# V and the running sums made pair by pair inside attention, and kept on chip

## The diff under test

V and the running sums are no longer made in the prologue. For each pair of heads one unit of work makes v of the pair (8 tiles of tokens, each three matmuls of 128 columns) in a score buffer of PSUM, ScalarE writes its high part and VectorE its rest straight in the slot that the products read; another unit makes the pair's running sums, which ScalarE copies to C. The DRAM copy of v is gone. q and k are stored once each, as rows of 2 KB, and a pair's load reads them twice: 16 transfers of 16 rows for a pair, where there were 7 transfers of 64 or 128 rows. Encoder keys are stored beside the keys, encoder values stay on chip and their products use 64 rows. The attention weights are loaded and split in three parts (q and k; v; output), projections start with the first quarter of the tokens, and the q and k store of both sequences is in SyncE's queue. GpSimd's split of the first expert weights is cut around the clearing of the two slots. The loops of attention over pairs are written out.

```diff
+SEQ = [("values", 0, None)]
+for _n in range(NP):
+    for _k in range(NU):
+        SEQ.append(("scores", _n, _k))
+        if _k == 3:
+            SEQ.append(("sums", _n, None))
+        if _k == 6 and _n + 1 < NP:
+            SEQ.append(("values", _n + 1, None))
...
+            def store_rows(b, name):
...
+                for s in range(2):
+                    sp.dma_start(dst[b, s, part, :, :, at[s]:at[s] + N], plain[name][64 * s:64 * s + 64, b]).then_inc(stacked[b], 16)
...
             def load(n, hf):
...
+                b, p = n // PAIRS, n % PAIRS
+                rows = slice(FD * (p // 2), FD * (p // 2 + 1))
+                for s in range(2):
+                    for r in range(4):
+                        at = slice(64 * s + FD * r, 64 * s + FD * (r + 1))
+                        sp.dma_start(qS[hf][at, :], sQ[b, s, r % 2, rows, p % 2, :]).then_inc(slot[hf], 16)
+                        sp.dma_start(kS[hf][at, (N + ENC) * s:(N + ENC) * (s + 1)], sK[b, s, r // 2, rows, p % 2, :])                          .then_inc(slot[hf], 16)
...
+            store_batch(0)
+            sp.wait_ge(slot_zeroed, 1)
+            sp.wait_ge(stacked[0], 16 * 8)
+            sp.wait_ge(enc_stored[0], 16 * 4)
+            load(0, 0)
+            store_batch(1)
+            sp.wait_ge(slot_zeroed, 2)
+            load(1, 1)
...
+            for n in range(2, NP):
+                sp.wait_ge(av_done, NU * (n - 1))
+                load(n, n % 2)
...
+            def values_hi(i, n):
+
+                if n < 2:
+                    act.wait_ge(slot_columns, n + 1)
+                else:
+                    act.wait_ge(av_done, NU * (n - 1))
+                act.wait_ge(s_ready, i + 1)
+                nc.scalar.activation(v_at[n % 2][:, :, :, 0:HD], Sb[i % S_BUFS].rearrange("p (t s e) -> p t s e", t=BT, s=2),
+                                     ACT.Copy).then_inc(v_hi, 1)
...
+            def values_lo(i, n):
+
+                v.wait_ge(v_hi, n + 1)
+                nc.vector.tensor_tensor(v_at[n % 2][:, :, :, HD + 1:2 * HD + 1], Sb[i % S_BUFS].rearrange("p (t s e) -> p t s e", t=BT, s=2),
+                                        v_at[n % 2][:, :, :, 0:HD], ALU.subtract).then_inc(v_lo, 1)
...
+            def bank_free(i):
+
+                kind, n, kk = SEQ[i - S_BUFS]
+                if kind == "scores":
+                    pe.wait_ge(sq_done, NU * n + kk + 1)
+                elif kind == "sums":
+                    pe.wait_ge(c_out, n + 1)
+                else:
+                    pe.wait_ge(v_lo, n + 1)
+
+            def values(i, n):
+
+                b, p = n // PAIRS, n % PAIRS
+                w = slice(V0 + P * p, V0 + P * (p + 1))
+                for t in range(BT):
+                    at = slice(N * b + P * t, N * b + P * (t + 1))
+                    last = three(Sb[i % S_BUFS][:, P * t:P * (t + 1)], hh[:, at], hl[:, at], wah[:, w], wal[:, w])
                 last.then_inc(s_ready, 1)
...
+            for i in range(LAG):
+                issue(i)
+            for i, (kind, n, kk) in enumerate(SEQ):
+                if i + LAG < len(SEQ):
+                    issue(i + LAG)
+                if kind == "scores":
+                    weighted(n, kk)
```

More of the change, by code:

```diff
@@ L186, in adaln_block @@
         T_TOK, T_DUMP = T_SLOT + NS, T_SLOT + NS + TILES
-        kenc_sb = hTf[:, 0:N].bitcast(F16).rearrange("p (b c s g t) -> p b c s g t", b=B, c=2, s=2, g=2)
-        kenc = [[[kenc_sb[:, b, part, s] for s in range(2)] for part in range(2)] for b in range(B)]
+        cums = [late(Cf, 1040 + 1024 * b, [N], F32) for b in range(B)]
+        ffs2 = late(Cf, 4 * 1040, [E * PF], F32)
+        plain = {n_: late(Cf, 8 * 1040 + 2048 * i, [B, 2, N], F16) for i, n_ in enumerate(("qh", "ql", "kh", "kl"))}
+        kencp = vst[:].rearrange("p i a v -> p (i a v)")[:, 0:512].rearrange("p (b c g t) -> p b c g t", b=B, c=2, g=2)
         vencst = sb("vencst", [P, B, PAIRS, VW], F16)
@@ L391, in part_at, with count_column @@
         def part_at(name, c, g):
[L393 to L414, removed]
+            return plain[name][:, c // 2, g, 512 * (c % 2):512 * (c % 2 + 1)]
+        def count_column(n):
+            return C[:, n, :, :, HD], hc[:, :, None].to_broadcast([P, BT, 2])
         block = ctx.enter_context(nc.Block())
@@ L447, in store_encoder_values @@
[L447 to L450, removed]
-            def load(n, hf):
[L454 to L489, removed]
@@ new lines, in store_batch @@
+            def store_batch(b):
+                sp.wait_ge(prj_out, 8 * (b + 1))
+                for name in ("qh", "ql", "kh", "kl"):
+                    store_rows(b, name)
+                sp.wait_ge(enc_lo, 2 * (b + 1))
+                store_encoder_keys(b)
+            store_batch(0)
[5 more added lines that the diff above has]
+            sp.wait_ge(slot_zeroed, 2)
@@ L493, in _ @@
+            load(1, 1)
+            sp.wait_ge(stacked[1], 16 * 8)
+            sp.wait_ge(enc_stored[1], 16 * 4)
             sp.dma_start(tab, tables).then_inc(ld_tab, 16)
             sp.dma_start(wm2, wmod[:, 3 * D:5 * D]).then_inc(ld_wm2, 16)
[L495 to L498, removed]
+            for n in range(2, NP):
+                sp.wait_ge(av_done, NU * (n - 1))
+                load(n, n % 2)
@@ L518, in _ @@
         def _(gp):
[L519 to L523, removed]
+            gp.memset(vencst[:, :, :, HD:HD + 1], 1.0)
+            gp.memset(vencst[:, :, :, VW - 1:VW], 0.0)
             gp.memset(sqb[:], SQ_BIAS).then_inc(setup_done, 1)
@@ new lines, in _, with projections_hi, encoder_hi @@
+            weights_hi(ld_wo, O0, WA)
+            act.wait_ge(setup_done, 1)
+            def projections_hi(c):
+                for u in range(4):
+                    act.wait_ge(prj_ps, c * 4 + (u + 1))
+                    nc.scalar.activation(part_at(("qh", "kh")[u // 2], c, u % 2), ps[:, 4 + u, :], ACT.Copy).then_inc(prj_hi, 1)
+            def encoder_hi(b):
+                act.wait_ge(enc_ps, 2 * b + 1)
+                nc.scalar.activation(kencp[:, b, 0], ps[:, 2 * b, 0:128].rearrange("p (g t) -> p g t", g=2), ACT.Copy).then_inc(enc_hi, 1)
+                act.wait_ge(enc_ps, 2 * b + 2)
+                for s in range(2):
+                    last = nc.scalar.activation(vencst[64 * s:64 * s + 64, b, :, 0:HD],
+                                                ps[64 * s:64 * s + 64, 2 * b + 1, :].rearrange("p (a e) -> p a e", e=HD), ACT.Copy)
+                last.then_inc(enc_hi, 1)
@@ new lines, in _ @@
+            for b in range(B):
+                projections_hi(2 * b)
+                encoder_hi(b)
+                projections_hi(2 * b + 1)
+            def values_hi(i, n):
[6 more added lines that the diff above has]
+                                     ACT.Copy).then_inc(v_hi, 1)
@@ new lines, in sums, with square @@
+            def sums(i, n):
+                if n == 4:
+                    act.wait_ge(ff_split, 3)
+                if n == PAIRS:
+                    for b in range(B):
+                        act.wait_ge(stacked[b], 16 * 8)
+                act.wait_ge(s_ready, i + 1)
+                nc.scalar.activation(C[:, n, :, :, 0:HD], Sb[i % S_BUFS].rearrange("p (t s e) -> p t s e", t=BT, s=2),
+                                     ACT.Copy).then_inc(c_out, 1)
+            def square(i, g):
+                act.wait_ge(s_ready, i + 1)
+                if g >= A_BUFS:
+                    act.wait_ge(av_done, g + 1 - A_BUFS)
+                nc.scalar.activation(A32[g % A_BUFS], Sb[i % S_BUFS], ACT.Square, bias=sqb[:, 0:1], scale=SQ_SCALE).then_inc(sq_done, 1)
@@ L886, in _ @@
-            last.then_inc(v_columns, 1)
-            v.sem_inc(v_out, 2)
-            with v.Fori(0, TILES // 4) as it:
-                for i in range(V_BUFS):
-                    for half in range(2):
-                        v.wait_ge(v_hi, it * 8 + (2 * i + half + 1))
-                        pair = v_st[i][:, 4 * half:4 * half + 4]
-                        nc.vector.tensor_tensor(pair[:, :, :, HD + 1:2 * HD + 1],
-                                                ps[:, half, :].rearrange("p (a s e) -> p a s e", a=4, s=2),
-                                                pair[:, :, :, 0:HD], ALU.subtract).then_inc(v_out, 1)
@@ L900, in _ @@
+            values_lo(0, 0)
+            for b in range(B):
+                v.wait_ge(chi_done, b + 1)
+                nc.vector.scalar_tensor_tensor(out=cl[:, N * b:N * b + N], in0=cums[b], scalar=0.5,
+                                               in1=ch[:, N * b:N * b + N], op0=ALU.mult, op1=ALU.subtract).then_inc(clo_done, 1)
+            v.wait_ge(wa_lo, 3)
             link(nc.vector.tensor_scalar(gtmp, gate[:], 0.0, 2.0, ALU.is_ge, ALU.mult))
@@ L927, in _ @@
             v.sem_inc(y_free, 4)
-            with v.Fori(0, NP // PI) as it:
-                for k in range(IU):
-                    low(it, k)
-                    if k >= 2 and (k - 2) % NU in DONE_AFTER:
```

(128 more changed lines are left out.)

307 lines of the change are left out of this document (123 added, 184 removed).

## The program it belongs to

```python
# x: (2, 1024, 128); h = layernorm(x) * (1 + ca) + sa
def taylor_exp(x):
    x2 = (x[..., :, None] * x[..., None, :]).reshape(*x.shape[:-1], FD * FD) / R2
    return jnp.concatenate([jnp.ones_like(x[..., :1]), x / RRD, x2 / RD], axis=-1)
q, k, v = ...                      # projections of h: 16 heads of 16, 16 and 64
x_enc = x[:, :ENC]                 # the first 64 tokens of h
k_enc, v_enc = ...                 # their projections with other weights
A_qk = jnp.tril(jnp.einsum('bhnd,bhmd->bhnm', q_f, k_f))      # q_f = taylor_exp(q) ...
y1 = jnp.einsum('bhnm,bhme->bhne', A_qk, v)
y2 = jnp.einsum('bhnm,bhme->bhne', jnp.einsum('bhnd,bhmd->bhnm', q_f, k_enc_f), v_enc)
k_state = k_enc_f.sum(axis=2, keepdims=True) + jnp.cumsum(k_f, axis=2)
z = 1.0 / ((q_f * k_state).sum(axis=-1) + EPS)
out = (y1 + y2) * z[..., None]     # then @ Wout.T, the gate and the residual
```

## Where the time went without the edit

| | |
|---|---|
| time, median of 3 runs | 679.94 us (679.46 to 680.88) |
| the profiled execution | 680.02 us, span 678.3 us |
| busy in the span | TensorE 444.8 us, VectorE 450.9, ScalarE 325.8, GpSimd 389.7 |
| DMA | 54.40 MB, mean 80 GB/s |
| mean granted TensorE clock | 0.859 of full speed |

### Profiler output for the unedited kernel

How to read it: one execution, slowest core, us unless ns; L and a number is a source line. 1 busy time by engine, 2 the same in 40 slices (tenths; PEclk the granted TensorE clock), 3 DMA queues, 4 the chain that set the end, 5 groups by cost and what they waited for, 6 DMA issues and landing times.

```text
span 678.3 us, 18967 instructions
## 1 busy us (share of the span) xinstructions
PE 444.8 (66%) x6780; PEld 326.7 (48%) x6781; DVE 450.9 (66%) x663; ACT 325.8 (48%) x483; POOL 389.7 (57%) x348
## 2 busy tenths in 40 slices
PE   4358002976888788878888885676331778797770
PEld 3123001324666566656656664666321556566650
DVE  6985001338999699979999999777777233243335
ACT  3456002657667567757776663464340333342333
POOL 0597301007999499949996996565201775575440
PEclk9579555989999799989998999898755698797895
DMA  8306835899322222222222210000020110111105
GB/s 298 156 3 162 183 132 154 183 180 200 91 70 68 70 68 69 68 70 69 68 69 68 80 58 2 1 0 1 1 63 4 50 50 31 35 51 32 30 34 185
DMA packets 50545, 54.40 MB, mean 80 GB/s; under 512 B 14258, under 2 KB 40242, under 8 KB 50100
## 3 DMA queue, kind: packets, MB, share of 16 engines
q1 hardware_dynamic: 43572, 44.04, 23.8%
q0 software_dynamic: 6912, 9.46, 5.6%
HBM read 30.78 MB, written 22.68 MB: 79 GB/s over the span
## 4 chain that ended last, share of the span: by engine, by line
PE 39%; DVE 22%; issue 13%; SPq 11%; DMA 7%; ACT 6%; POOL 1%; DVEq 1%; ACTq 0%; POOLq 0%
DVE arena L917 9%; PE ps L1220 6%; SPq L413 6%; PE ps L1232 5%; PE ps L1233 4%; PE ps L1234 4%; ACT arena L736 4%; PE ps L1140 4%; DVE arena L956 3%; SPq L445 3%; PE ps L1390 2%; DMA scratch_v<-vst 2%; PE ps L1142 2%; PE ps L1141 2%; PE ps L1367 2%
## 5 line engine op out<-in xcount | busy, mean ns | idle before, releaser
L917 DVE TENSOR_TENSOR arena<-arena 128x1024 f16<-128x1024 f32 x112 | 194.4, 1770 | 14.8 <-ACT arena L736 9.6
L736 ACT ACTIVATE arena<-ps,sqb 128x1024 f32<-128x1024 f32 x128 | 138.5, 1114 | 73.7 <-PE ps L1220 35.9
L1232 PE MATMUL ps<-arena 128*128 128x65 f16 x1152 | 123.1, 195 | 36.6 <-DVE arena L917 34.7
L1232 PEld LDWEIGHTS ps<-arena 128*128 128x128 bf16 x1152 | 108.5, 98 | 70.4 <-DVE arena L917 60.2
L1233 PE MATMUL ps<-arena 128*128 128x64 f16 x1152 | 122.8, 197 | 0.0
L1234 PE MATMUL ps<-arena 128*128 128x65 f16 x1152 | 122.3, 194 | 0.0
L568 POOL TENSOR_SCALAR_AFFINE_SELECT arena<-arena 128x256 f32<-128x256 f32 (+2 forms) x112 | 99.6, 917 | 18.2 <-ACT arena L736 17.8
L1233 PEld LDWEIGHTS ps<-arena 128*128 128x128 bf16 x1152 | 109.1, 99 | 1.4 <-issue 1.1
L1234 PEld LDWEIGHTS ps<-arena 128*128 128x128 f16 x1152 | 109.2, 101 | 0.0
L1220 PE MATMUL ps<-arena 128*128 128x512 f16 (+3 forms) x416 | 97.4, 335 | 10.5 <-issue 7.1
L770 ACT ACTIVATE arena<-ps,b1s 128x128 f32<-128x128 f32 x160 | 45.6, 368 | 100.2 <-PE ps L1142 98.6
(11 more groups left out here) (231 smaller groups left out, 1264.3 us busy)
## 6 DMA issues: line engine op xcount, KB each, us to landing
arena<-scratch_v SPq DMA_DIRECT2D x16, 520.0 KB, 3.4
scratch_v<-vst SPq DMA_DIRECT2D x8, 520.0 KB, 8.5
arena<-scratch_q SPq DMA_DIRECT2D x16, 256.0 KB, 2.9
arena<-scratch_k SPq DMA_DIRECT2D x32, 128.0 KB, 2.9
scratch_v<-arena SPq DMA_DIRECT2D x4, 520.0 KB, 8.4
scratch_v<-hTf SPq DMA_DIRECT2D x4, 520.0 KB, 9.3
arena<-w_dram SPq DMA_DIRECT2D x1, 2048.0 KB, 13.7
C<-w_dram SPq DMA_DIRECT2D x1, 2048.0 KB, 17.9
```

Source lines behind the costliest of these rows:

```text
L736: nc.scalar.activation(A32[k % A_BUFS], Sb[k % S_BUFS], ACT.Square, bias=sqb[:, 0:1], scale=SQ_SCALE).then_inc(sq_done, 1)
L917: nc.vector.tensor_tensor(Alo[k % A_BUFS], a, hi, ALU.subtract).then_inc(lo_done, 1)
L1232: mm(y, hi[:, off:off + P], vv[:, 0:HD + 1], start=first and n == 0, stop=True, skip_group_check=True)
```

## Measured

Run time went down by 9.7%.

The changed kernel takes 614.91 us (median of 4 runs, 613.52 to 616.21), the kernel before, timed beside it, 680.41 us. The ratio is 0.9029, with a 95% interval of 0.899 to 0.9069: 65.5 us less. The profiled execution took 614.05 us with a span of 611.9 us.

The account below looks back on a forecast made before the run. It took SyncE's queue to bound the prologue and VectorE attention, TensorE close behind. 680 - 82 (prologue) + 25 (VectorE) + 16 (handover) + 5 (second load) = 644 us, 8 times in 10 between 622 and 664 us.

Parts of the forecast that it names:

- the change removes half of the q and k bytes from the prologue: Prologue: the v store and half of the q and k bytes go, part of first scores coming 82 us earlier.
- first scores at 73 us, 82 us earlier: Prologue: first scores at 73 us where they came at 154.8, all 82 us of it on the path.
- the one for stores and loads: Prologue, from about 40 us: eight stores and four small ones some 18 us, 16 loads about 10, landing a few more.
- v's store is part of what holds the prologue: Prologue: SyncE's queue holds the chain of waits, a v store takes 8 us to land; the change removes that store.
- 25 us of VectorE's time: Attention: one subtraction over 1024 columns and a small copy, 1.6 us a pair, 25 us in all.
- 16 us of handover: Attention: values unit keeps its score buffer until VectorE has read it, holding TensorE's next scores; 1 us a pair, 16 us.
- 5 us for the late second load: Start of attention: the second pair's load stands behind the second sequence's stores, 5 us, once.
- the new matmuls: Attention: 48 short matmuls a pair at 58 ns, 2.8 us a pair on TensorE, nearly what it had idle.
- The strongest way to a slower kernel: Attention: handover or 16 late small transfers stretch each pair 6 us; with late second load about 699 us; slower: 0.04.

## Looking back

### Why the prediction was right on the way and wrong on the size

The forecast was 644 us (622 to 664), faster; measured were 614.9 us. The direction and the plan (a shorter prologue, partly given back in attention) were right, but two of its terms were wrong in size: the first scores came 16.8 us before the forecast, and attention gave back 32.5 us where 46 were allowed. Together these make the 29 us by which the time is under the forecast and outside the range.

**The main cause of the outcome** is the prologue: the first scores of attention start at 56.2 us instead of 154.8, while attention became 32.5 us longer (263.7 to 296.2 us from the first scores to the last sums) and the rest stayed (259.8 and 259.5 us). Two kernels between the old and the new one show what the 65.5 us are made of:

| kernel | time, us | first scores, us | step |
|---|---|---|---|
| before | 680.4 | 154.8 | |
| before, with only the DRAM copies of q, k and encoder keys laid out so that 64 entries are outermost in a store, not 4 | 653.0 | 131.3 | -27.4 |
| changed kernel, with q and k still stored twice in that layout and loaded in 5 large transfers a pair | 623.8 | 65.3 | -29.2 |
| changed kernel | 614.9 | 56.2 | -8.9 |

The second step moved the first scores by 66.0 us and the time by 29.2 only, because in it attention grew from 262.7 to 297.8 us.

The first step is a cause that the prediction had not seen. **What it said: the change removes half of the q and k bytes from the prologue; it priced these stores by their number, and their form does not occur in it.** What ran: each old store had an outer dimension of 4, and stores of that form, put back in the changed kernel, kept the DMA engines 26% busy at 102 GB/s, while the same doubled bytes with 64 entries outermost ran at 89% and 246 GB/s. With the old form that kernel took 667.05 us, with the new one 623.77: 43.3 us for the layout, and only 8.9 us (to 614.9) for storing twice with 5 larger loads a pair in place of 16. With the old form each of the first sequence's 16 stores raised its semaphore 5 times, with the new form 16 times, and with the old form four packets were in flight for 36.7 of 44 us. The Trainium skill, "DMA: Bandwidth & Descriptors", in its section on why a DMA increments its semaphore by 16, says that a transfer uses the largest number of engines up to 16 that divides the slowest dimension of both sides; 4 of 16 is 0.25, and the trace's 0.26 agrees. In the kernel before, where the layout alone was worth 27.4 us, those stores also stood ahead of the v stores in SyncE's queue, and one wait of ScalarE for a v buffer lasted 46.9 us, with TensorE behind it for 46.5 us.

**What it said: first scores at 73 us, 82 us earlier.** They came at 56.2, 16.8 us before that. The term that was mis-sized is the one for stores and loads: 33 us were allowed from the first store (40) to the first scores, and the trace shows 19.9 (36.3 to 56.2). The eight stores and four small ones were issued in some 10 us, the 16 small loads took 0.42 us each in the queue, 7.4 us in all, and landed 1.8 us later. The forecast had 18 us for these twelve stores, 1.5 us each, and 10 for the loads. In the old queue an issue had taken 0.56 to 2.1 us for q and 1.7 to 6.7 for k; in the changed kernel it took 0.5 to 1.1 us. The other 3.7 us of the 16.8 are the first store itself, at 36.3 and not 40.

**What it said: v's store is part of what holds the prologue, a v store taking 8 us to land.** Twelve stores of 512 KB put back ahead of the first load cost 15.2 us, first scores 17.7 us later, at 347 GB/s. In the ladder above the step that takes v out moves the first scores by 66.0 us (131.3 to 65.3); by that measure about 48 of these are not the transfers. The measure may be low, since it was taken with the data ready: in the kernel before with the new layout, the chain of waits still stands 15.9 us on a v store and 11.8 us on the encoder's values until they land. That the 48 are the making of v and of the sums for all pairs ahead of attention, and the waits of TensorE, ScalarE and VectorE for each other, is argued: no run put that work back alone, and the cause of this part stays open. The same step also holds the new order of the prologue. The split of the weights in parts is not in it: with the weights split whole again the kernel took 612.6 us, the same.

**What it said: attention grows by 25 us of VectorE's time, 16 us of handover and 5 us for the late second load, 46 in all.** It grew by 32.5 us. The term for VectorE's work failed: its busy time between the first scores and the last sums did not grow by 25 us, it fell a little, from 243.5 us of 263.7 to 239.0 of 296.2. The new work was there, and dearer than said: 1.21 us a pair for the rest of v, as forecast, and 1.76 for the copy of 16 counts, for which 0.2 was allowed. But the rests of the squared scores took 1.33 us instead of 1.77. In both traces these take 1.21 us where no instruction of GpSimd overlaps them. Summed over all 128 of them, GpSimd's tensor instructions overlapped them for 201 us in the kernel before and 92 us after, counted from the instructions' starts and durations. With 43 of those of before, where the overlap was mostly with GpSimd's own subtraction, the mean was 2.38 us; with 61, where it was mostly with GpSimd's masks, 1.41 us. The Trainium skill, "SBUF — State Buffer", section "SBUF: two separate sides", says that VectorE with two SBUF inputs and GpSimd, when it reads SBUF, take a shared port pair as an exclusive lock; the 1.21 and 2.38 us agree. This fits a VectorE that had been the limit of the old attention in part through what GpSimd cost it, a cost of which some went away where the new units stretched the pair. It is read from the overlaps; no run changed GpSimd's work alone. What a run does show is the reverse: with the count copy moved to ScalarE, 28 us less for VectorE, the kernel took 613.5 us, no difference that can be measured; 12 us came back as longer rests and 13 as idle time.

**The handover** was the right mechanism. Waits of TensorE in the kernel after, from 56 to 353 us:

```profile
PE ps L1227 <- DVE arena L854: 27.5, 15, 2.0
```

L1227 is the scores, L854 VectorE's rest of v: 1.8 us for each of 15 pairs in which TensorE may not overwrite the values buffer, where 1 us was allowed. The steady pair, seen between two equal places of the chain of waits, takes 17.7 us:

```profile
94.02 1.13 DVE arena L881
95.15 1.15 DVE arena L854
...
99.33 1.13 ACT arena L694
100.53 1.64 POOL arena L541
102.17 1.60 POOL arena L528 x2
...
105.13 0.42 DVE C L903
105.55 2.62 DVE arena L881 x2
108.17 1.79 DVE C L892
```

The next such place is at 111.75 us. In the kernel before, a quiet pair, from its first addition into C to that of the next pair, took 15.6 us. One such pair of before and one of after (length; TensorE, its weight loads, VectorE, ScalarE, GpSimd busy; granted clock, DMA share, GB/s):

```profile
182.40:198.00 15.60, 13.18 (x293) 10.02 (x291) 15.42 (x14) 10.92 (x10) 14.71 (x13) 1.00 0.26 76
...
111.00:128.70 17.70, 15.65 (x340) 13.06 (x339) 14.39 (x15) 12.76 (x12) 12.25 (x13) 1.00 0.13 33
```

That is 2.1 us more a pair, where 2.6 us were forecast, and it is made up otherwise: the new matmuls, put at nothing because TensorE had about as much idle, are 2.5 us of TensorE's busy time (13.2 to 15.7), while VectorE's fell by 1.0 (15.4 to 14.4). That TensorE's work and the handover now set the pair is argued from this, and from the count copy whose move gave nothing.

The growth of 32.5 us adds up as follows. From the first pair's first addition into C to the last pair's it is 24.2 us (244.6 to 268.8), less than 15 times 2.1, because three of these 15 intervals were long in the kernel before already: 19.9, 18.8 and 17.2 us, with a granted clock of 0.83, 0.91 and 0.90. The three long ones of the kernel after took 18.7, 18.7 and 18.5 us at 0.91. The last pair adds 1.2 us. The first pair adds 7.1 (first scores to the first addition into C, 12.0 us before and 19.1 after), and not for the reason given: no wait for the second load shows in the trace. VectorE was in two long instructions instead, the halves of the running sums:

```profile
50.45 12.23 DVE cl L860 x2
...
66.08 1.70 DVE arena L881
```

so its first rest came 9.9 us after the first scores (56.2 to 66.1), where it was 3.0 us in the kernel before. TensorE's granted clock was also lower there, 0.51 from 55 to 62 us where it was 1.00 in the first 17 us of the old attention; what that added was not separated.

**The strongest way to a slower kernel** that was named, 16 small loads arriving late, did not happen: with q and k stored twice and 5 large loads a pair instead, the steady pairs were as long (17.7 us), and attention took 297.8 us against 296.2. Nor did the handover stretch a pair by 6 us.

### What to carry to other kernels

Before pricing a queue of stores by its bytes, look at the DMA busy share while it is full: a share of a quarter with a waiting queue meant here that the transfers ran on 4 engines, and the outermost dimension of the access pattern is the place to look. The share can hide it: in the kernel before it was 0.72 from 50 to 85 us, since GpSimd's queue moved 16 stores of its own at the same time. There the issues of 1.7 to 6.7 us and the 5 instead of 16 raises of the semaphore for a store were the signs. A saved wait is worth what stands behind it in the same queue, here the v stores and three engines. Compare the pace of equal pairs and not the mean over all: here the mean over 16 pairs had three intervals with a lower granted clock in it. And VectorE's time for an instruction is not a constant where GpSimd works beside it: adding work to VectorE, or taking it away, moves the overlap and with it the time of the other instructions, so the sum of busy times said little here on the next kernel's pace.

### What the runs showed of the hardware that was not expected

- The copy of 128x16 numbers took 0.17 us in the first pair, with no GpSimd instruction beside it, and 1.87 us (median) in the others:

```profile
L892 DVE COPY C<-hc x16: 170/1868/1873, 71.1 to 341.2; 128x16 f32<-128x16 f32 x16
```

In the pair that was looked at, the copy starts at 90.36 us and ends at 92.23, and GpSimd's subtraction, begun at 89.42, ends at 92.19: the small copy ends with it, as if it had waited.

- Two VectorE instructions of 128x1024 with two SBUF inputs took 3.43 and 8.96 us while GpSimd split the expert weights (instructions of 5.24 and 8.78 us); the same two took 1.19 and 4.53 us in the kernel before, beside instructions of 0.95 and 3.60 us:

```profile
L860 DVE SCALAR_TENSOR_TENSOR cl<-C,ch x2: 3431/6194/8957, 50.4 to 53.7; 128x1024 f16<-128x1024 f32 x2
```

- GpSimd's times moved too, and not all one way: its masks of 128x256 took 843 ns each before and 650 ns after, its scaling of 128x1024 1042 ns before and 1552 ns after.
